# Expert rows summed in memory by accumulating scatters, in a fused block of mixer, routing and experts

**Profiler page.** How to read it: one execution, slowest core, us unless ns; L and a number is a source line. 1 busy time by engine, 2 the same in 40 slices (tenths; PEclk the granted TensorE clock), 3 DMA queues, 4 the chain that set the end, 5 groups by cost and what they waited for, 6 DMA issues and landing times.

```text
span 751.6 us, 9183 instructions
## 1 busy us (share of the span) xinstructions
PE 685.0 (91%) x3297; PEld 476.0 (63%) x3297; DVE 401.0 (53%) x735; ACT 296.5 (39%) x565; POOL 223.0 (30%) x217
## 2 busy tenths in 40 slices
PE   4798888999998799999999999999998999998894
PEld 3565656777666567886665655565564566686673
DVE  3758759678588857762224222122122133688897
ACT  3434785665746623323225333133232143323311
POOL 1254464745436200001000001001000002788883
PEclk9789998999999999999999999999999999999998
DMA  8750000000131004007777877767988772666664
GB/s 270 258 197 0 1 15 28 15 29 15 42 134 63 14 1 140 1 1 258 269 284 291 321 277 263 272 248 284 310 303 302 267 267 80 181 173 193 210 189 147
DMA packets 48328, 124.27 MB, mean 165 GB/s; under 512 B 6152, under 2 KB 10268, under 8 KB 48284
## 3 DMA queue, kind: packets, MB, share of 16 engines
q1 hardware_dynamic: 41884, 102.72, 38.4%
q0 software_dynamic: 6400, 20.98, 9.9%
HBM read 110.83 MB, written 12.85 MB: 165 GB/s over the span
## 4 chain that ended last, share of the span: by engine, by line
PE 37%; DVE 10%; DMA 9%; issue 7%; ACT 3%; POOL 2%; SPq 1%; DVEq 0%; POOLq 0%; ACTq 0%
PE bank L1663 14%; PE bank L1718 9%; PE bank L1675 7%; PE bank L1735 5%; DMA expert_rows<-ye 4%; DMA egu<-in_L_ffn_Wu_dram 3%; DVE egu L1361 2%; ACT xsH L851 1%; DVE prod L1207 1%; DMA xg<-h_rows,slot_tok 1%; DVE ed L1361 1%; DVE egu L1362 1%; PE bank L1706 1%; PE bank L1766 1%; ACT prodH L865 1%
## 5 line engine op out<-in xcount | busy, mean ns | idle before, releaser
L1663 PE MATMUL bank<-xsH,wguH 128*128 128x512 f32 x352 | 144.1, 409 | 7.4 <-issue 2.9
L1663 PE MATMUL bank<-xsL,wguH 128*128 128x512 f32 x352 | 138.3, 393 | 0.0
L1663 PE MATMUL bank<-xsH,wguL 128*128 128x512 f32 x352 | 138.0, 392 | 0.0
L668 POOL DMA_INDIRECT xg<-h_rows,slot_tok x16 | 15.4, 962 | 334.6 <-PE bank L1706 242.1
L1718 PE MATMUL bank<-egu,xeT 128*64 128x352 f32 x512 | 82.6, 477 | 8.9 <-DMA egu<-in_L_ffn_Wu_dram 8.8
L1663 PEld LDWEIGHTS bank<-xsH,wguH 128*128 128x128 f32 x352 | 66.7, 189 | 33.7 <-issue 15.1
L1675 PE MATMUL bank<-wdH,prodH 128*128 128x512 f32 x176 | 74.2, 421 | 12.1 <-DVE prodL L1209 9.6
L865 ACT ACTIVATE prodH<-prod 128x512 fp32r<-128x512 f32 x38 | 24.0, 631 | 140.3 <-DVE prod L1207 133.9
L1663 PEld LDWEIGHTS bank<-xsL,wguH 128*128 128x128 f32 x352 | 66.4, 189 | 14.7
L1663 PEld LDWEIGHTS bank<-xsH,wguL 128*128 128x128 f32 x352 | 66.6, 189 | 12.9 <-issue 0.7
L1207 DVE TENSOR_TENSOR prod<-bank,silu 128x512 f32<-128x512 f32 x38 | 26.2, 688 | 83.3 <-PE bank L1663 60.2
(11 more groups left out here) (225 smaller groups left out, 1117.5 us busy)
## 6 DMA issues: line engine op xcount, KB each, us to landing
egu<-in_L_ffn_Wg_dram SPq DMA_DIRECT2D x32, 704.0 KB
egu<-in_L_ffn_Wu_dram SPq DMA_DIRECT2D x32, 704.0 KB
ed<-in_L_ffn_Wd_dram SPq DMA_DIRECT2D x32, 512.0 KB, 6.1
h2T<-in_L_wmod_dram SPq DMA_DIRECT2D x6, 1024.0 KB, 9.1
ed<-in_L_ffn_Wd_dram SPq DMA_DIRECT2D x32, 192.0 KB, 7.3
expert_rows<-ye SPq DMA_DIRECT2D x17, 256.0 KB, 8.1
h_rows<-ho SPq DMA_DIRECT2D x16, 256.0 KB, 2.0
out_dram<-xres SPq DMA_DIRECT2D x16, 256.0 KB
```

The source lines that it names most:

```text
L1663: ins = mm.matmul(bk[:, :], l[f][:, w, c, :], r[:, c, :], start=(k == 0), stop=(k == 3 * C - 1))
```

**Timings so far.**

| | us |
| --- | --- |
| median of three runs | 750.3 |
| profiled execution, its own time | 753.79 |
| profiled execution, span | 751.6 |
| TensorE (PE) busy | 685.0 |
| VectorE (DVE) busy | 401.0 |
| ScalarE (ACT) busy | 296.5 |
| GpSimd (POOL) busy | 223.0 |

**Computes.**

```python
# x: (2, 1024, 512) float32; mod = silu(c) @ wmod gives sa, ca, ga, sb, cb, gb
h = _layernorm(x) * (1 + ca) + sa
x = x + ga * attn(h, ...)                  # token shift, k and v, a scan over the rows, Wo
h = _layernorm(x) * (1 + cb) + sb
x = x + gb * ffn(h, ...)

def ffn(x):                                # E 32 experts, K 4 of them for a row, F 352, FS 1408, CAP 64
    probs = softmax(x @ Wr)
    topw, topi = top_k(probs, K);  topw = topw / sum(topw)
    shared = silu(x @ Wsg) * (x @ Wsu) @ Wsd * sigmoid(x @ Wse)
    oh = one_hot(topi.reshape(-1), E)
    pos = (cumsum(oh, axis=0) * oh).sum(-1) - 1        # the pair's place in its expert
    valid = pos < CAP
    xe[sel, pos] += x[tok] * valid                     # 64 rows for each expert
    ye = (silu(xe @ Wg) * (xe @ Wu)) @ Wd
    return shared.at[tok].add(ye[sel, pos] * (w * valid))
```

**Change tried.** Three things. A pair's 128 result rows, one expert in each half of the partitions, are added into a zeroed array of 2048 rows by two accumulating scatters on GpSimd, one expert each and one after the other; the fetch of the next rows is issued ahead of them. The merge then loads 16 finished tiles by five plain loads and needs one add for each tile; the last tiles and all gate multiplies go to VectorE, and the experts' places reach into unit 12. Third, two tiles of the first stage are normalized earlier, and the routing's mask, scan and count move later in their units.

```diff
-    ye_dram = nc.dram_tensor("expert_rows", (E * CAP + P, H), F32, kind="Internal").ap()
+    sums_dram = nc.dram_tensor("expert_sums", (B * T, H), F32, kind="Internal").ap()
...
-    PLACES = [(u, k) for u in range(PAIRS_FROM[0], MERGE) for k in range(2 * PARTS[UNITS[u][0]] + GT)
+    JOINS = {(1, 1): (0, 1), (1, 2): (2, 3), (2, 0): (4, 5, 6, 7), (2, 1): (8, 9), (2, 2): (10, 11), (3, 1): (12, 13, 14, 15)}
+    GATES = {(1, 3): (0, 1, 2, 3), (2, 1): (4, 5, 6, 7), (3, 0): (8, 9, 10, 11)}
+    JOINED_FIRST = 8
+    PLACES = [(u, k) for u in range(PAIRS_FROM[0], MERGE + 1) for k in range(2 * PARTS[UNITS[u][0]] + GT)
...
     # SyncE
-    sp.dma_start(ye_dram[E * CAP:E * CAP + P, :], ye[:, :]).then_inc(zero_sent, 16)
+    for i in range(NT):
+        sp.dma_start(sums_dram[i * P:(i + 1) * P, :], ye[:, :]).then_inc(zero_sent, 16)
...
-        sp.wait_ge(ye_ok, j + 1)
-        sp.dma_start(ye_dram[j * P:(j + 1) * P, :], ye[:, :]).then_inc(ye_sent, 16)
-        sp.wait_ge(ye_sent, 16 * (j + 1))
-        sp.sem_inc(ye_free, 1)
...
+    sp.wait_ge(added, 32 * NP)
+    for k, (i, n) in enumerate(((0, 4), (4, 4), (8, 4), (12, 3), (15, 1))):
+        at = sums_dram[i * P:(i + n) * P, :].rearrange("(i p) h -> p i h", p=P)
+        w, lo = (scd, 0) if i == 8 else (scd, 4 * H) if i == 15 else (scr, 8 * H if i == 12 else i * H)
+        sp.dma_start(w[:, lo:lo + n * H].rearrange("p (i h) -> p i h", h=H), at).then_inc(y_in[k], 16)
...
     # GpSimd
     mix_rows(0)
+    first_rstd(4)
...
+    def add_rows(j):
+        pool.wait_ge(ye_ok, j + 1)
+        for e in range(2):
+            if j or e:
+                pool.wait_ge(added, 16 * (2 * j + e))
+            n = (e + 1) * CAP
+            gp.indirect_dma_start(sums_dram[:, :], bass.IndirectOffsetOnAxis(slot_to[0:n, e, j:j + 1], axis=0),
+                                  ye[0:n, :], None, bounds_check=B * T - 1, oob_is_err=False,
+                                  compute_op=ALU.add).then_inc(added, 16)
...
-    for i in range(NT):
-        if i >= NY:
-            pool.wait_ge(y_read, i - NY + 1)
-        for k in range(TOP_K):
-            gp.indirect_dma_start(yg[i % NY][:, k, :], None, ye_dram[:, :],
-                                  bass.IndirectOffsetOnAxis(y_idx[:, i, k:k + 1], axis=0),
-                                  bounds_check=E * CAP + P - 1, oob_is_err=False).then_inc(y_in[i % NY], 16)
-        if 0 <= i - 6 < len(LAST_ON_POOL):
-            close(LAST_ON_POOL[i - 6])
+    fetch_rows(0)
+    fetch_rows(1)
+    pool.wait_ge(zero_sent, 16 * NT)
+    for j in range(NP):
+        if j + 2 < NP:
+            fetch_rows(j + 2)
+        add_rows(j)
...
     # ScalarE, pair_out and take_tile
-        act.wait_ge(ye_free, j + 1)
+        else:
+            act.wait_ge(added, 32 * j)
         a.activation(ye[:, :], eyB[:, :], ACT.Copy, scale=slot_w[:, j:j + 1]).then_inc(ye_ok, 1)
...
+        if n >= LAST_TAKEN:
+            return
...
     # VectorE, slot_table
-        v.tensor_copy(slot_tok[:, :], tokB[:, 0:NP]).then_inc(tab_ok, 1)
+        link(v.tensor_scalar(to_f[:, 0, :], tokB[:, 0:NP], -1.0, 0.0, ALU.add, ALU.max))
+        v.tensor_copy(slot_tok[:, :], to_f[:, 0, :]).then_inc(tab_ok, 1)
+        link(v.tensor_scalar(to_f[:, 1, :], tokB[:, 0:NP], 0.0, float(FAR), ALU.is_equal, ALU.mult))
+        link(v.tensor_tensor(to_f[:, 1, :], to_f[:, 1, :], to_f[:, 0, :], ALU.add))
+        link(v.tensor_copy(slot_to[:, 0, :], to_f[:, 1, :]))
+        link(v.memset(to_f[0:CAP, 1, :], float(FAR)))
+        v.tensor_copy(slot_to[:, 1, :], to_f[:, 1, :]).then_inc(tab_ok, 1)
...
     # VectorE, the merge
-        link(v.tensor_tensor(y[:, 0:2, :], y[:, 0:2, :], y[:, 2:4, :], ALU.add))
-        link(v.tensor_tensor(y[:, 0, :], y[:, 0, :], y[:, 1, :], ALU.add))
-        v.tensor_tensor(xres[:, i, :], xres[:, i, :], y[:, 0, :], ALU.add).then_inc(y_read, 1)
+    def join(i):
+        dve.wait_ge(y_in[i // GT if i < NT - 1 else NG], 16)
+        p = len(PARTS) - (2 if i >= JOINED_FIRST else 1)
+        dve.wait_ge(x_acc, tile(p, 0, i) - FIRST_TAKEN + 1)
+        v.tensor_tensor(xres[:, i, :], xres[:, i, :], sum_at[i], ALU.add).then_inc(y_read, 1)
...
     # VectorE, down: the last group
+        if n >= LAST_TAKEN:
+            dve.wait_ge(d_full[m % 2], n // 2 + 1)
+            dve.wait_ge(y_read, i + 1)
+            v.scalar_tensor_tensor(xres[:, i, :], dB[m % 2][:, :], sigma[:, i:i + 1], xres[:, i, :],
+                                   ALU.mult, ALU.add).then_inc(d_used[m % 2], 1)
+            return
...
     # VectorE, first stage and routing
+    first_rows(HB + 2)
+    first_rows(HB + 3)
     h_lo(1)
...
-            for i in (HB + 2, HB + 3, 2, 3):
+            for i in (2, 3):
                 first_rows(i)
...
-            if u == EARLY and f == 1:
-                experts_mask()
...
-        if u == EARLY:
-            pairs_before()
...
+        if u == EARLY:
+            experts_mask()
+            pairs_before()
...
     # TensorE, unit 4
             half(p, g, f, 0)
             pair_stages(u, 2 * f)
-            if u == ROUTE and f == 0:
-                positions()
...
             half(p, g, f, 1)
+            if u == ROUTE and f == 0:
+                positions()
```

More of the change, by code:

```diff
@@ L213, in build @@
             slotw = sb("slotw", [P, NT, TOP_K], F32, pb)
-            y_idx = sb("y_idx", [P, NT, TOP_K], U32, pb)
             slot_tok = sb("slot_tok", [P, NP], U32, pb)
             slot_w = sb("slot_w", [P, NP], F32, pb)
-            zrow = sb("zrow", [P, 1], F32, pb)
+            slot_to = sb("slot_to", [P, 2, NP], U32, pb)
+            to_f = sb("to_f", [P, 2, NP], F32, pb)
             w_hi = sb("w_hi", [P, NT * TOP_K], F32R, pb)
@@ L223, in build @@
         onehot = scr[:, 512:512 + NT * TOP_K * E].rearrange("p (i k e) -> p i k e", k=TOP_K, e=E)
-        top_e, odd, pos, over, idx_f = (scr[:, at:at + NT * TOP_K].rearrange("p (i k) -> p i k", k=TOP_K)
-                                        for at in range(5120, 5120 + 5 * NT * TOP_K, NT * TOP_K))
+        top_e, odd, pos, over = (scr[:, at:at + NT * TOP_K].rearrange("p (i k) -> p i k", k=TOP_K)
+                                 for at in range(5120, 5120 + 4 * NT * TOP_K, NT * TOP_K))
         picked = scd[:, 0:NT * TOP_K * E].rearrange("p (i k e) -> p i k e", k=TOP_K, e=E)
@@ L241, in build @@
         tokB = bank[3][:, 0:3 * NP]
-        YW = TOP_K * H
-        yg = [w.rearrange("p (k h) -> p k h", k=TOP_K) for w in (scr[:, 0:YW], scr[:, YW:2 * YW], scd[:, 0:YW])]
-        NY = len(yg)
+        sum_at = ([scr[:, k * H:(k + 1) * H] for k in range(8)] + [scd[:, k * H:(k + 1) * H] for k in range(4)]
+                  + [scr[:, k * H:(k + 1) * H] for k in range(8, 11)] + [scd[:, 4 * H:5 * H]])
         MERGE = NG * (len(PARTS) - 1)
@@ L264, in build @@
          prod_ok, phi_ok, plo_ok, d_full0, d_full1, d_used0, d_used1, xs_ok, x_acc, zero_ok, zero_sent, hot_used,
-         xg_in, et_full, et_taken, eg_full, esilu_ok, eprod_ok, ey_full, ye_ok, ye_sent, ye_free,
-         gu_in, dn_in, y_in0, y_in1, y_in2, y_used, y_read, final_ok, out_done) = sems(
+         xg_in, et_full, et_taken, eg_full, esilu_ok, eprod_ok, ey_full, ye_ok, added,
+         gu_in, dn_in, y_in0, y_in1, y_in2, y_in3, y_in4, y_read, final_ok, out_done) = sems(
              "w_in w_read sg_exp rb_ok shift_ok ex_ok pos_full mask_ok scan_ok route_ok "
@@ L270, in build @@
              "prod_ok phi_ok plo_ok d_full0 d_full1 d_used0 d_used1 xs_ok x_acc zero_ok zero_sent hot_used "
-             "xg_in et_full et_taken eg_full esilu_ok eprod_ok ey_full ye_ok ye_sent ye_free "
-             "gu_in dn_in y_in0 y_in1 y_in2 y_used y_read final_ok out_done")
+             "xg_in et_full et_taken eg_full esilu_ok eprod_ok ey_full ye_ok added "
+             "gu_in dn_in y_in0 y_in1 y_in2 y_in3 y_in4 y_read final_ok out_done")
         x_first = sems("x_first0 x_first1")
@@ L276, in build @@
         h2_sent = (h2_sent0, h2_sent1, h2_sent2)
-        d_full, d_used, y_in = (d_full0, d_full1), (d_used0, d_used1), (y_in0, y_in1, y_in2)
+        d_full, d_used, y_in = (d_full0, d_full1), (d_used0, d_used1), (y_in0, y_in1, y_in2, y_in3, y_in4)
         GATE, LNW, LNB, CC, TD, TF = 0, 4, 8, 12, 20, 21
@@ L440, in build @@
         FIRST_TAKEN = tile(0, EARLY, 0)
+        FOUR_FROM = tile(len(PARTS) - 1, 1, 0)
+        LAST_TAKEN = tile(len(PARTS) - 1, NG - 1, 0)
         def taken(p, g, m):
             n = tile(p, g, m)
-            return (ytmp + [xg, ye])[n % 4] if p == len(PARTS) - 1 else ytmp[n % 2]
+            return (ytmp + [xg, ye])[n % 4] if n >= FOUR_FROM else ytmp[n % 2]
         def load_shared(sp, p, parts=range(3)):
@@ L529, in _ @@
                 load_down(0)
-                sp.wait_ge(zero_sent, 16)
-                sp.sem_inc(ye_free, 1)
                 for j in range(NP):
@@ L537, in _ @@
                         load_down(j + 1)
-                    if NP // 2 + 1 <= j < NP // 2 + 4:
+                    if NP // 2 <= j < NP // 2 + 3:
```

(93 more changed lines are left out.)

**Effect.** Faster: a run takes 3.2% less time than it did.

The changed kernel takes 725.19 us (median of four runs, 725.0 to 727.03) against 750.03 us before: the ratio is 0.9676, with a 95% interval from 0.9646 to 0.9706, so 24.3 us less. The profiled execution took 725.1 us, its span is 723.3 us.

A forecast was written before the change was run, and what follows sets the result against it. The prediction took TensorE to bound the kernel where the change acts, so only its idle time and the tail could be won. Terms: 8 + 2 + 3 + 4.5 - 4 = 13.5 us less, from 750.3 to 737 us, between 724 and 758.

The forecast's parts named there:

- the merge with the tail: Merge and kernel end: 3 us of TensorE waits won in the merge, plus about 4.5 us less at the tail.
- the charge for the scatters: After the last pair: two scatters and a 1 MB load stand before the first join, charged at 4 us.
- The store holds back the next weights, 8 us: Expert stretch: SyncE's queue holds weights until a pair's rows land; scatters on GpSimd free it, 8 of 8.8 us won.
- The new order: First stage and scan: the first wave's rows cost one 3.2 us wait; reordering gives about 2 us more, an estimate.
- Three adds become one and 64 gathers vanish: Merge: one VectorE add per tile for three, no GpSimd gathers; 3 us of TensorE waits counted as won.
- The tail: After the last matmul: four tail adds and a combine delay the last gate multiply; one bank add remains, about 4.5 us less.
- The scatters fit narrowly: Expert stretch: two scatters in a row take some 15 to 18 us, within about 21 us per pair with 63 places.
- The way to the other side: Expert stretch: scatters of 11 us or more make pairs 24 us; ScalarE stalls fifteen times, near 780 us; slower overall 0.18.

**Why the prediction was right, and where its sum fell short.**

The main cause of the 24.3 us is that the expert rows are summed in memory. That takes two things out of the kernel: the merge's gathers and adds, worth 13.1 us when the kernel before is run with one gather and no adds for each tile (734.6 us, ratio 0.9825), and the store on SyncE's queue, worth 8.0 us when only its wait is moved off that queue (740.44 us, ratio 0.9893). The new order of the first stage and the routing is worth 5.5 us alone (743.92 us, ratio 0.9927). With all three edits in the kernel before, and no scatter at all, it takes 720.05 us, ratio 0.9641. So these removals are enough for the whole gain, and the scatters bring none of their own.

The forecast was 737 us, faster, from a sum of 13.5 us, with a range from 724 to 758. The direction and the mechanisms hold; the sum is 10.8 us short, and the measured 725.19 us lies only just inside the range. Against the single runs the order is 3.5 us too small in the sum, the merge with the tail 5.6, and the charge for the scatters is 1.4 us more than the ratios show. Point by point:

- *The store holds back the next weights, 8 us.* Right in cause and size: TensorE's wait for weights fell from 8.8 us to 1.6 in the changed kernel, and with only the store's wait moved off the queue it fell to 0.9 us and 8.0 us were won.
- *The new order: a wait of 3.2 us goes, and about 2 us more.* Read so it comes to 5.2 us, and 5.5 were measured. But the sum has one term of 2 us for it: the 3.2 us were named and not added. In the traces 2.3 us of the lead come ahead of the routing and 3.9 in it, where the mask and the scan on VectorE stood in front of TensorE. That gap was 2.93 us long, and the matmuls behind it ran for 3.6 us at a granted clock of 0.55, taking 0.63 us and not 0.39. So here the gap cost its own length and the slow matmuls after it.
- *Three adds become one and 64 gathers vanish, 3 us of waits, and 4.5 us at the tail.* The tail was right in size: from the last matmul's start to the last gate multiply's start it went from 6.1 us to 1.6. (Between the two stood two adds, three gate multiplies and the last tile's three adds, not four adds and a combine.) The merge was the largest term that was mis-sized. TensorE's listed waits there are 9.0 us, and the sum hoped for a third of them. With one gather and no adds none is left, and 13.1 us were won where 7.5 were counted, some 3 us of them at the tail. With the adds alone left out TensorE's end moved by 9.2 us, but the kernel gained only 7.6 us, because the gathers then ended last: VectorE stood 4.8 us for the last one. Behind the chain of adds stood a second one, of gathers, and the change removes both.
- *The scatters fit narrowly, a pair in 21 us, 4 us charged after the last pair.* They fit, and more narrowly than forecast. Pairs come every 18.7 us, by TensorE's first and last down product of the pairs on the chain that ended last (start us, us):

```profile
358.21 2.73 PE bank L1744 x12
...
638.65 2.73 PE bank L1744 x12
```

  The forecast stretched the whole step of the kernel before by 63 over 53. But a pair's own products take what they took (32 of gate and up 4.88 us, 12 of down 2.73 us in both kernels), and the fifteen steps before held 8.8 us of waits for weights. Where ScalarE waited for the second scatter, eight times and 26.4 us in all, it was 15.5 to 19.5 us from the end of one filling of `ye`, the pair's result rows, to the start of the next. One case:

```profile
440.88 0.69 ACT L885 ACTIVATE ye<-bank,slot_w 128x512 f32<-128x512 f32 x1 [1.94 <-PE bank L1744]
460.24 0.69 ACT L885 ACTIVATE ye<-bank,slot_w 128x512 f32<-128x512 f32 x1 [5.01 <-DMA expert_sums<-ye,slot_to]
```

  With 53 places in the changed kernel ScalarE waits 55.4 us, TensorE has four new waits of 6.9 us, and the time is 732.0 us. The charge of 4 us was put in the wrong place: the first join stood 1.3 us for its sums, and TensorE not at all for them. In the expert stretch, though, the changed kernel is 5.2 us behind the kernel that has the three removals and no scatter, in one profiled execution of each (379.8 us against 374.6 between the same two events); by the two ratios it is 2.6 us slower overall, with intervals that overlap. What the scatters cost stays open between these, and no run parts them from the longer stretch of places or from the zeroing of the sums.
- *The way to the other side, scatters of 11 us or more, some 780 us.* The condition didn't come about: a scatter takes GpSimd 1.56 us to issue (median), and the second of a pair begins 4.5 to 9.7 us after the first. The run with 53 places shows that the mechanism is real.

The waits of VectorE in the changed kernel, from 640 us to the end, that bear on the charge for the first join:

```profile
DVE xres L1223 <- PE bank L1684: 3.0, 2, 1.8
DVE xres L1375 <- DMA egu<-expert_sums: 1.3, 1, 1.3
```

One scatter for a pair instead of two was not tried: a token can have both experts of a pair, and the kernel never puts two additions to one row into one transfer. The Trainium skill, "DMA: Bandwidth & Descriptors", in "Rules for kernel authors", says that the indices of an accumulating scatter must be unique within one DMA, and that an accumulating DMA must not run beside another on the same bytes; no run here shows either.

**What to carry to other kernels.**

In this kernel the wait that SyncE made for one store's landing held back the weight loads behind it: with the consumers waiting for the landing the queue was free, 8.0 us for moving a semaphore. When a merge has a chain on an engine and a chain of transfers, ask what would end last next: taking out the adds alone gave 7.6 us here, the adds and the gathers together 13.1. Count a TensorE gap with what the matmuls behind it take, not by its length alone: in the kernel before, the 32 gate and up matmuls took 6.65 and 6.58 us behind waits for weights of 2.71 and 2.96 us, and 4.95 us behind waits of 1.47 and 1.67. And add up a forecast's terms from its own text once more: a wait of 3.2 us that was named here never reached the sum.

**What the runs showed of the hardware that was not expected.**

In the kernel before, each of GpSimd's nine gate multiplies lengthened a VectorE add that lay beside it, by 1.0 to 1.4 us. One case on the timeline, VectorE and GpSimd:

```profile
732.49 2.12 DVE L1363 TENSOR_TENSOR xres<-xres,egu 128x512 f32<-128x512 f32 x1
...
732.76 1.29 POOL L677 TENSOR_TENSOR xres<-xres,gate_b 128x512 f32<-128x512 f32 x1
```

The same add takes 0.69 us with no multiply beside it; the 1.43 us more are about the multiply's own 1.29. In the merge of the kernel before this line's mean is 952 ns, and in the changed kernel, where GpSimd multiplies nothing there, the adds go at 684 ns, as the groups of lines show (busy us, mean ns):

```profile
L1363 DVE TENSOR_TENSOR xres<-xres,egu 128x512 f32<-128x512 f32 x11 | 10.5, 952 | 0.4
```

```profile
L1375 DVE TENSOR_TENSOR xres<-xres,egu 128x512 f32<-128x512 f32 x11 | 7.0, 684 | 1.3 <-DMA egu<-expert_sums 1.3
```

The Trainium skill, "SBUF — State Buffer", in "Who interferes with whom", states that a VectorE instruction with two SBUF inputs contends with a GpSimd instruction that reads SBUF, and that the pair of ports which the two engines share is an exclusive lock. The trace agrees, 2.12 us being close to 0.69 and 1.29 in a row. The add starts first here (732.49 us against 732.76), and still it is the add that is lengthened. What moving the multiplies alone is worth was not run; with one gather and no adds the nine multiplies were still on GpSimd, and no wait of TensorE was left.

An accumulating scatter lands about as long after its issue as a plain gather, with half the rows: the median from issue to landing is 7.0 us for the scatters, which add 64 rows each, and 6.8 for the gathers of a pair's 128 rows, in the same loaded stretch, by the DMA issues of the changed kernel:

```profile
expert_sums<-ye,slot_to POOLq DMA_INDIRECT x32, 7.0
xg<-h_rows,slot_tok POOLq DMA_INDIRECT x16, 6.8
```
